# Three more modifier weight pieces have their block sums prepared in DRAM, and the residual transfer goes in two halves per batch

## The edit

The pieces ("A", 9), ("C", 9) and ("D", 8) of both layers are added to those whose sums are prepared in DRAM: 7 copies and 5 adding transfers for each piece and layer. Those of layer 0 are prepared during slots 1 to 6 of round 0, those of layer 1 during rounds 0 and 1. In each round they are then loaded with their sums, 896 KB each where 512 KB were loaded before, and GpSimd's twelve additions on them drop out of the turn. The batches of layer 1 move to other slots. The transfer that adds `pc` to `xs` goes as two halves for each batch, each issued after its own last addition.

```diff
@@ -149,6 +149,11 @@
 def seven(n):
 
     return CH <= n < SLOTS - 1
+
+
+def summed_up(n):
+
+    return n == CH or n > CH + 1
 
 
 def amid(n):
@@ -270,7 +275,7 @@
 for piece_key, stage_at in PIECES:
 
     both = (stage_at, stage_at + 1) if piece_key[1] == "E" else (stage_at,)
-    stage_loads[stage_at] += 2 if piece_key[1] in ("A", "C") and piece_key[2] >= CH else 1
+    stage_loads[stage_at] += 2 if piece_key[1] in ("A", "C") and summed_up(piece_key[2]) else 1
     STAGE_NTH[piece_key] = stage_loads[stage_at]
     STAGE_FREE[piece_key] = max(LAST_OP[stage_held[at][-1]] if stage_held[at] else N_FOLD for at in both)
     for at in both:
@@ -279,26 +284,27 @@
 SUMMED = []
 for sum_r in range(ROUNDS):
     SUMMED += [(sum_r, "A", CH), (sum_r, "C", CH)]
-    for sum_n in range(CH + 1, SLOTS):
-        down_first = sum_n > CH + 1
-        SUMMED += [(sum_r, "A", sum_n), (sum_r, *(("D", sum_n - 1) if down_first else ("C", sum_n))),
-                   (sum_r, *(("C", sum_n) if down_first else ("D", sum_n - 1)))]
+    for sum_n in range(CH + 2, SLOTS):
+        SUMMED += [(sum_r, "A", sum_n), (sum_r, "D", sum_n - 1), (sum_r, "C", sum_n)]
 SUM_AT = {key: 4 * n for n, key in enumerate(SUMMED)}
 
 
+
 PIECES_READY = (("A", 1), ("E", 1), ("A", 2), ("A", 3), ("E", 3), ("A", 4), ("A", 5), ("E", 5), ("A", 6), ("A", 7))
+LATE = (("A", CH + 1), ("C", CH + 1), ("D", CH))
 BATCHES_READY = [[(0, *piece) for piece in PIECES_READY[first:last]] for first, last in ((0, 2), (2, 5), (5, 8), (8, 10))]
 EARLY = len(BATCHES_READY)
-BATCHES_READY += [[(1, *piece)] for piece in PIECES_READY]
+BATCHES_READY += [[(0, *piece)] for piece in LATE] + [[(1, *piece)] for piece in PIECES_READY + LATE]
 READY_IN = {piece: n for n, batch in enumerate(BATCHES_READY) for piece in batch}
-BATCH_AT = {(r, CH + n): EARLY + r * len(PIECES_READY) // 2 + n for r in range(2) for n in range(len(PIECES_READY) // 2)}
+BATCH_SLOTS = [(0, 1), (0, 2), (0, 4)] + [(0, CH + n) for n in range(6)] + [(1, 2)] + [(1, CH + n) for n in range(6)]
+BATCH_AT = {slot: EARLY + n for n, slot in enumerate(BATCH_SLOTS)}
 COPIES = 7
 PLAIN_RING = {"P": 4, "A0": 0, "A1": 4, "U0": 8, "U1": 14, "d0": 0, "d1": 4, "u0": 8, "u1": 14}
 
 
 def build(nc, x_t, codes, roles, fold_w, cms_w, mod_w, ada_w, vecs, avecs, out):
     folded = nc.dram_tensor("folded", (FOLDS, 2, P, PIECE), F32, kind="Internal").ap()
-    ready_up = nc.dram_tensor("ready_up", (LAYERS, CH, STAGE_BLOCKS, P, BLK), F32, kind="Internal").ap()
+    ready_up = nc.dram_tensor("ready_up", (LAYERS, CH + 3, STAGE_BLOCKS, P, BLK), F32, kind="Internal").ap()
     ready_pair = nc.dram_tensor("ready_pair", (LAYERS, PAIRS, STAGE_BLOCKS, P, 2 * BLK), F32, kind="Internal").ap()
     x_mid = nc.dram_tensor("x_mid", (2, P, GROUP, KT, T), F32, kind="Internal").ap()
     ctx = ExitStack()
@@ -453,7 +459,9 @@
 
             if kind == "E":
                 return ready_pair[layer, n // 2, :, :, :], PAIR_AT
-            return ready_up[layer, n, :, :, :], UP_AT
+            if kind == "D":
+                return ready_up[layer, CH + 2, :, :, :], DOWN_AT
+            return ready_up[layer, 0 if kind == "C" else n, :, :, :], UP_AT
 
         def plain_down_at(r, n, b, m):
 
@@ -582,12 +590,15 @@
                 for layer, kind, n in BATCHES_READY[batch]:
                     to, at = ready_piece(layer, kind, n)
                     for block, m, k in ((A11, 0, 0), (A12, 0, 1), (S4, 0, 1), (S1, 1, 0), (S3, 1, 0), (S2, 1, 1), (A22, 1, 1)):
-                        if kind == "E":
-                            src = cms_w[2 * (layer * CH + n - 1 + k) + 1, :, :].rearrange("p (k m n) -> p k m n", k=2, m=2)
+                        if kind in ("D", "E"):
+                            src = mod_w[3 * (layer * CH + n - CH) + 2, :, :] if kind == "D" else cms_w[2 * (layer * CH + n - 1 + k) + 1, :, :]
+                            src = src.rearrange("p (k m n) -> p k m n", k=2, m=2)
+                            src = src[:, k:k + 1, :, :] if kind == "D" else src
                         else:
-                            src = cms_w[2 * (layer * CH + n), :, :].rearrange("p (k m n) -> p k m n", k=4, m=2)
+                            src = cms_w[2 * (layer * CH + n), :, :] if n < CH else mod_w[3 * (layer * CH + n - CH) + "AC".index(kind), :, :]
+                            src = src.rearrange("p (k m n) -> p k m n", k=4, m=2)
                             src = src[:, 2 * k:2 * k + 2, :, :]
-                        sp.dma_start(to[at[block], :, :].rearrange("p (k n) -> p k n", k=2), src[:, :, m, :]).then_inc(copied[batch], 16)
+                        sp.dma_start(to[at[block], :, :].rearrange("p (k n) -> p k n", k=src.shape[1]), src[:, :, m, :]).then_inc(copied[batch], 16)
 
             def load_attend(r):
                 layer = r // 2
@@ -598,8 +609,8 @@
 
             def load_up(r, n, part="A"):
                 layer = r // 2
-                if n < CH:
-                    load_ready((r, "A", n))
+                if not summed_up(n):
+                    load_ready((r, part, n))
                 else:
                     load((r, part, n), mod_w[3 * (layer * CH + n - CH) + "AC".index(part), :, :])
 
@@ -607,6 +618,8 @@
                 layer = r // 2
                 if n < CH:
                     load((r, "D", n), cms_w[2 * (layer * CH + n) + 1, :, :])
+                elif n == CH:
+                    load_ready((r, "D", n))
                 else:
                     load((r, "D", n), mod_w[3 * (layer * CH + n - CH) + 2, :, :])
 
@@ -733,6 +746,13 @@
                         pool.dma_start(rows(w, at[block]), rows(w, at[S3]), accum_op=ALU.add,
                                        max_dma_last_dim=8192).then_inc(prepared[batch], 16)
 
+            def sum_ahead(r, n):
+
+                if (r, n - 2) in BATCH_AT:
+                    sum_twice(BATCH_AT[r, n - 2])
+                if (r, n - 1) in BATCH_AT:
+                    sum_once(BATCH_AT[r, n - 1])
+
             def hidden_sum(r, n, blk):
 
                 if blk == T1:
@@ -779,8 +799,9 @@
                         pool.wait_ge(x_in, 16)
                     else:
                         pool.wait_ge(x_res, 16 * r)
-                pool.wait_ge(added, added_at(r, CH - 1, b, KT - 1))
-                pool.dma_start(xs[:, b, :, :], pc[:, b, :, :], accum_op=ALU.add).then_inc(res_added[b], 16)
+                for m in (0, 2):
+                    pool.wait_ge(added, added_at(r, CH - 1, b, m + 1))
+                    pool.dma_start(xs[:, b, m:m + 2, :], pc[:, b, m:m + 2, :], accum_op=ALU.add).then_inc(res_added[b], 16)
 
             for batch in range(EARLY):
                 sum_once(batch)
@@ -793,33 +814,32 @@
                     if n % 2 and paired(n):
                         pair_sum(r, i, T1, 0)
                         pair_sum(r, i, T1, 1)
+                        sum_ahead(r, n)
                         for j in range(2):
                             pair_sum(r, i, T3, j)
                             pair_sum(r, i, T2, j)
                     elif n % 2 == 0:
                         pair_sum(r, i - 1, T4, 0)
                         pair_sum(r, i - 1, T4, 1)
+                        sum_ahead(r, n)
                 sums((r, "A", CH))
                 sums((r, "C", CH))
                 residual(r, 0)
                 for n in range(CH, SLOTS - 1):
                     if n > CH:
                         hidden_sum(r, n - 1, T4)
-                    sums((r, "A", n + 1))
                     if n == CH:
                         residual(r, 1)
-                        sums((r, "C", n + 1))
-                    sums((r, "D", n))
-                    if n > CH:
+                    else:
+                        sums((r, "A", n + 1))
+                        sums((r, "D", n))
                         sums((r, "C", n + 1))
                     hidden_sum(r, n, T1)
                     hidden_sum(r, n, T3)
                     hidden_sum(r, n, T2)
-                    if (r, n - 2) in BATCH_AT:
-                        sum_twice(BATCH_AT[r, n - 2])
-                    if (r, n - 1) in BATCH_AT:
-                        sum_once(BATCH_AT[r, n - 1])
+                    sum_ahead(r, n)
                 hidden_sum(r, SLOTS - 2, T4)
+                sum_ahead(r, SLOTS - 1)
 
 
         @block.tensor
@@ -1357,10 +1377,10 @@
                 act.wait_ge(cms_t, t0 + CMS_T[T2])
                 operand_hi(vc, T2, raw[:, 2:4, :], cms_hi)
                 act.wait_ge(cms_t, t0 + CMS_T[T3])
-                act.wait_ge(res_added[0], 16 * (r + 1))
+                act.wait_ge(res_added[0], 32 * (r + 1))
                 operand_hi(vc, T3, raw[:, 0:2, :], cms_hi)
                 act.wait_ge(cms_t, t0 + CMS_T[T4])
-                act.wait_ge(res_added[1], 16 * (r + 1))
+                act.wait_ge(res_added[1], 32 * (r + 1))
                 act.wait_ge(cms_lo, r * BUILDS + BUILT[B22])
                 operand_hi(vc, T4, raw[:, 2:4, :], cms_hi)
 
@@ -1822,7 +1842,7 @@
                 elif n > CH:
```

(2 more changed lines are left out.)

## The computation

```python
attn_out = softmax((x @ Wq) @ (x @ Wk).T * scale) @ (x @ Wv) @ Wp + bp
cms_out  = gelu(attn_out @ cW1 + cb1) @ cW2 + cb2 + one_hot(target_codes)
concat   = [attn_out, cms_out]
modifier = gelu(concat @ mW1 + mb1) @ mW2 + mb2
out      = clip(x + cms_out + modifier, 0, 1)
# then per batch: y = out + gelu(out @ Wd + bd) @ Wu + bu; layernorm(y) * gamma + beta
```

## The kernel as it stood

| what | before |
|---|---|
| median of 3 runs | 2130.74 us (2130.68 to 2132.3) |
| profiled execution's own time | 2130.36 us |
| its span | 2128.4 us |
| TensorE matmul busy | 2076.7 us, 98% |
| VectorE busy | 1617.5 us, 76% |
| ScalarE busy | 1095.2 us, 51% |
| GpSimd busy | 742.0 us, 35% |
| share of TensorE in the chain that ended last | 81% |
| share of VectorE in that chain | 12% |
| GpSimd sums on staged pieces (four groups of 92) | 338.4 us |
| granted TensorE clock, as a share of full speed | 0.998 |

### Its profile

One profiled execution on the slowest core, in us unless ns is written; L12 is line 12 of the kernel. 1 busy time (PEld: TensorE's weight loads), 2 busy tenths in 40 slices (PEclk: granted clock), 3 DMA queues, 4 the chain that ended last, 5 costly groups with the idle time before them and its releaser, 6 DMA issues.

```text
span 2128.4 us, 24934 instructions
## 1 busy us (share of the span) xinstructions
PE 2076.7 (98%) x9112; PEld 1695.8 (80%) x9112; DVE 1617.5 (76%) x1927; ACT 1095.2 (51%) x1623; POOL 742.0 (35%) x704
## 2 busy tenths in 40 slices
PE   8999999999999999999999999999999999999997
PEld 6888887888787887888887888788888888778884
DVE  4358878777867878877776887977686888887676
ACT  5256635454447654544553755544444666354444
POOL 1243336663002234766100232655400042455520
PEclk9999999999999999999999999999999999999999
DMA  8892243443212323443303222312130323321211
GB/s 299 236 233 85 96 116 93 118 108 88 104 67 82 122 74 88 125 120 89 119 26 131 87 70 83 74 60 60 48 121 6 144 73 108 85 60 50 60 60 40
DMA packets 170984, 207.77 MB, mean 98 GB/s; under 512 B 9152, under 2 KB 135616, under 8 KB 166864
## 3 DMA queue, kind: packets, MB, share of 16 engines
q1 hardware_dynamic: 164448, 174.35, 25.1%
q0 software_dynamic: 5184, 25.54, 6.6%
q10 hardware_dynamic: 1232, 6.29, 0.8%
HBM read 185.18 MB, written 53.48 MB: 112 GB/s over the span
## 4 chain that ended last, share of the span: by engine, by line
PE 81%; DVE 12%; ACT 3%; issue 3%; DMA 2%; SPq 0%; ACTq 0%; DVEq 0%
PE bank L832 27%; PE bank L834 27%; PE bank L833 27%; DVE ring L1678 2%; DVE vc L1720 2%; DMA fold_staging<-fold_w 1%; DVE pc L1845 1%; ACT ring L1233 1%; DVE lsum L2123 1%; DVE xa L1715 1%; DVE pc L1947 1%; ACT raw L1376 1%; PE bank L1201 0%; DVE xs L2128 0%; DVE xs L2081 0%
## 5 line engine op out<-in xcount | busy, mean ns | idle before, releaser
L1678 DVE TENSOR_TENSOR ring<-stage,ring 128x1024 fp32r<-128x1024 f32 (+1 forms) x288 | 362.5, 1270 | 93.1 <-ACT ring L1233 92.7
L832 PE MATMUL bank<-xa,ring 128*128 128x512 f32 x1016 | 396.7, 390 | 4.3 <-DVE xs L2081 2.1
L833 PE MATMUL bank<-xa,ring 128*128 128x512 f32 x1016 | 395.4, 389 | 0.0
L834 PE MATMUL bank<-xa,ring 128*128 128x512 f32 x1016 | 395.4, 389 | 0.0
L1233 ACT ACTIVATE ring<-stage 128x1024 fp32r<-128x1024 f32 (+1 forms) x288 | 271.4, 963 | 116.1 <-PE bank L834 66.0
L832 PE MATMUL bank<-ph_hi,ring 128*128 128x512 f32 x808 | 317.5, 393 | 6.2 <-issue 2.3
L834 PE MATMUL bank<-ph_hi,ring 128*128 128x512 f32 x808 | 314.6, 389 | 0.0
L833 PE MATMUL bank<-ph_lo,ring 128*128 128x512 f32 x808 | 314.5, 389 | 0.0
L832 PE MATMUL bank<-vc,ring 128*128 128x512 f32 x704 | 275.7, 392 | 9.8 <-DVE ring L1678 6.1
L833 PE MATMUL bank<-vc,ring 128*128 128x512 f32 x704 | 274.1, 389 | 0.0
L834 PE MATMUL bank<-vc,ring 128*128 128x512 f32 x704 | 274.1, 389 | 0.0
(11 more groups left out here) (185 smaller groups left out, 3668.7 us busy)
## 6 DMA issues: line engine op xcount, KB each, us to landing
stage<-mod_w SPq DMA_DIRECT2D x128, 256.0 KB, 3.4
stage<-ready_up SPq DMA_DIRECT2D x28, 896.0 KB, 5.1
stage_pair<-ready_pair SPq DMA_DIRECT2D x12, 1792.0 KB, 9.6
stage<-mod_w SPq DMA_DIRECT2D x32, 512.0 KB, 5.1
ready_up<-cms_w SPq DMA_DIRECT2D x98, 128.0 KB, 3.7
ready_pair<-cms_w SPq DMA_DIRECT2D x42, 256.0 KB, 5.0
ready_up<-ready_up POOLq DMA_DIRECT2D x70, 128.0 KB, 5.2
fold_staging<-fold_w SPq DMA_DIRECT2D x16, 512.0 KB, 5.3
```

Of the source, the lines that this page charges most:

```text
L832: pe.matmul(dst, lh, rh, start=start and n == 0, stop=False, skip_group_check=not start)
L833: pe.matmul(dst, lh, rl, start=False, stop=False, skip_group_check=not start)
L834: done = pe.matmul(dst, ll, rh, start=False, stop=n == last, skip_group_check=not start)
L1678: dve.tensor_tensor(ring_part(key, 1), staged(key), f32(ring_part(key, 0)), ALU.subtract).then_inc(w_lo, 1)
```

## Expected

VectorE was taken to set the pace at the four turns, with TensorE able to gain only its idle time. Savings of 2.6 us for rounds 0 and 3 each and 1.2 for 1 and 2 each, 7.6 in all, gave 2123.1 us, range 2117 to 2130.

## Measured

Change in run time: -0.30%.

| | before | after |
|---|---|---|
| median of 8 runs each | 2132.34 us (2130.68 to 2133.32) | 2125.43 us (2124.33 to 2126.76) |
| ratio, with its 95% interval | | 0.9970 (0.9961 to 0.9978) |
| profiled execution's own time | 2130.36 us | 2125.54 us |
| its span | 2128.4 us | 2123.9 us |

The kernel became faster by 6.9 us, or 0.30%. The forecast was 2123.1 us, in the range of 2117 to 2130 us. One execution of the kernel before, among those beside the last two experiments, took 7471 us and is left out of every comparison.

The account below looks back on a forecast made before the run.

Parts of the forecast that it names:

- VectorE sets the pace at the turn and GpSimd slows it: Turn from cms to the modifier: TensorE runs dry behind VectorE, whose 128x1024 builds take 1.76 us at the median, 1.22 fastest.
- the 2.45 us of the forecast: Turn of round 0: time that would do for the two builds taking 4.69 us beside GpSimd's sums.
- Some 5 us of VectorE time a turn: Between the last down products and T4, about eight large VectorE steps get back some 5 us a turn.
- the 0.5 us for each step outside the pair: Large VectorE steps before T4: one pair gets back 2.2 us, the others about 0.5 us each.
- TensorE can gain only its idle time: Four windows at the turns: TensorE's gain is limited to idle time of 1.90, 2.42, 2.55 and 3.45 us, 10.3 together.
- The wait for T3 goes wholly: TensorE's first wait at the turn goes; part of those for slot 9's split weights stays; 7.6 us gained in all.
- T4 still waits for the residual: At the turn, operand T4 waits for residual transfers, 9.0 us at the median, now sharing queues with larger loads.
- The other side: Round 0 preparation holds up GpSimd or loads, residual 3 us later each turn: TensorE stalls 15 us, about 2138 us; slower 0.08.

Follow-up runs that it names:

- the last two experiments: Changed kernel with GpSimd's descriptor scratch raised from 1024 to 2048 bytes, 2122.09 us; changed kernel with whole residual transfers and the third load held behind them, 2113.31 us.

## Review

### Why the prediction was right, and what its sum missed

**What the time is made of.** The main cause of the measured gain of 6.9 us (0.30%) is VectorE's time at the turn from cms to the modifier: its twelve builds of 128x1024 from `pc` fell from a median of 1.76 to 1.22 us once GpSimd summed no staged pieces beside them. With those sums merely left out of the kernel before, all else as it was, it took 2117.3 us against 2130.9, so the freed VectorE is worth 13.6 us, not 6.9. The change keeps half of that. The other half went to one wait: operand T4 overwrites the second batch's `pc` and so has to wait for the transfer that adds it to the residual. ScalarE waits 24.8 us for these transfers over four turns, where before no wait for them stood in its profile and with the sums merely left out it waited 15.7. Most of the loss comes with the larger loads: with whole transfers and the prepared pieces the kernel took 2122.8 us, 5.6 us more than with the sums left out, in the same set of runs. With the second batch's transfer left out of the changed kernel it took 2112.9 us.

**VectorE sets the pace at the turn and GpSimd slows it.** Right. The first pair of builds fell from 4.69 to 2.36 us, near the 2.45 us of the forecast. Beside the sums the steps of the two engines had taken turns in lockstep, as the trace of the kernel before shows in round 0:

```profile
313.68 2.92 DVE L2041 SCALAR_TENSOR_TENSOR raw<-raw,pc 128x1024 f32<-128x1024 f32 x1
...
318.20 1.75 DVE L2047 TENSOR_TENSOR raw<-pc 128x1024 f32<-128x1024 f32 x1
319.88 1.76 DVE L1720 TENSOR_TENSOR vc<-raw,vc 128x1024 fp32r<-128x1024 f32 x1
321.68 1.65 DVE L2051 SCALAR_TENSOR_TENSOR raw<-raw,pc 128x1024 f32<-128x1024 f32 x1
323.36 3.31 DVE L1720 TENSOR_TENSOR vc<-raw,vc 128x1024 fp32r<-128x1024 f32 x2
```

```profile
318.84 1.72 POOL L708 TENSOR_TENSOR stage<-stage 128x256 f32<-128x256 f32 x1
320.52 1.72 POOL L709 TENSOR_TENSOR stage<-stage 128x256 f32<-128x256 f32 x1
322.32 1.59 POOL L711 TENSOR_TENSOR stage<-stage 128x256 f32<-128x256 f32 x1
323.99 1.60 POOL L713 TENSOR_TENSOR stage<-stage 128x256 f32<-128x256 f32 x1
```

The Trainium skill, "SBUF — State Buffer", section "Who interferes with whom", says that a VectorE instruction with two SBUF inputs contends with a GpSimd instruction that reads SBUF, under an exclusive lock; this trace agrees, with 1.68 to 1.80 us from one start of VectorE to the next beside the sums and 1.14 to 1.26 us without them.

**Some 5 us of VectorE time a turn.** Right in kind, a little low: T3 was ready 5.8 us sooner in round 0 by the clock, though the turn began 0.7 us later, so 6.5 us. The term that was too small is the 0.5 us for each step outside the pair: the one at 313.68 had taken 2.92 us, and gave back 1.7.

**TensorE can gain only its idle time, 10.3 us in four windows of 10 to 20 us behind the turns.** This step failed. With the second batch's transfer left out, the matmuls behind the four turns gained 16.8 us on those ahead of them. The windows left out other stretches with waits: in round 0 a wait of 1.5 us stands at 331.8 us, behind the window's end at 330. And part of what TensorE loses is no idle time in the profile: the first matmul behind a late weight or operand is written down as busy for 0.50 us instead of 0.39, and the next one starts 0.33 us behind it instead of 0.23.

```profile
325.05 0.50 PE L832 MATMUL bank<-vc,ring 128*128 128x512 f32 x1 [1.68 <-DVE vc L1720]
```

With whole transfers and the third of the larger loads held back until the second batch's transfer had landed, TensorE's busy time itself was 2072.0 us, against 2076.7 before, for the same 9112 matmuls.

**The wait for T3 goes wholly, part of the later ones stays: 2.6 us in rounds 0 and 3, 1.2 us in rounds 1 and 2, 7.6 us in all.** The wait for T3, 1.7 us in rounds 0 and 3 each, did go wholly. But TensorE now waited for T4 instead, 0.70 us in round 0, and the 1.5 us wait for the split weights of slot 9 stayed. In the trace the matmuls behind the turns of rounds 0 to 3 gained 1.3, -0.2, 1.0 and 3.2 us on those ahead, 5.2 us in all. Round 1 gained nothing: TensorE had not waited for T4 there before, and now waited 0.52 us for it. That the sum came out near the measured 6.9 us is in good part luck, as two of its terms were too small and their errors cancelled: what was to be had (16.8 us, not 10.3) and what would be kept back (11.6 us, not 2.7).

**T4 still waits for the residual, which shares the queues with larger loads.** Right as a mechanism, and mis-sized. In the kernel before the second batch's transfer had landed 0.1 to 2.6 us ahead of the time at which ScalarE came to T4, and so cost nothing; with VectorE some 6 us faster it is late in every turn. With the third load held back until the second batch's transfer had landed, on top of whole transfers, that transfer took 7.3 to 9.1 us instead of 9.9 to 11.6, and the kernel 2113.3 us instead of 2122.8. In rounds 0 and 1 copies that prepare later pieces moved back with the load. The Trainium skill, "DMA: Bandwidth & Descriptors", section "Issuing engines are not separate DMA queues", says that transfers started by different engines run on the same 16 DMA engines and interleave; this agrees with it, as SyncE's loads lengthened GpSimd's transfer.

**The halved transfers.** The prediction gave them no price. The fourth half was issued 4.2 to 4.6 us after its data was ready, in each turn only when the second half had landed. Whole transfers in place of the halves gave 2122.8 us, and the halves with twice the room for GpSimd's descriptors 2122.1 us, both some 3 us under the change's 2125.4. As these are three sets of runs, the gains say it better: 8.1 and 10.3 us against 6.9, so that for whole transfers the difference is not clear of noise. By themselves the halves bring little: put into the kernel before, they made it 0.12% faster (interval 0.02 to 0.21%), in its trace by holding GpSimd's sums back from VectorE.

**The other side.** The prediction's way to a slower kernel was that preparing pieces in round 0 holds up other work, and that a residual delayed by 3 us a turn costs 15 us. Preparing more pieces in round 0 cost nothing that can be told from noise: ahead of the first turn the traces of all kernels lie within 1.7 us of the one before, on both sides, whether they prepare more pieces or not. The delay did appear: with whole transfers the second batch's took 0.9, 1.1, 2.3 and 3.2 us longer in rounds 0 to 3 than with the sums left out and loads of 512 KB. Between those two kernels lie 5.6 us, not 15.

What stays open: whether the wide spread with the halves alone (2123 to 2131 us) comes from the landing times of the transfers; how the 9.5 us that holding the third load back brings split in rounds 0 and 1 between the load and the copies that moved back with it; and what decides in which turn a half transfer is held.

### What to carry to other kernels

When work leaves an engine that sets the pace, list every other thing that the next steps wait for and work out when it would be ready; here the residual's transfer had landed just in time before (in round 1 by 0.1 us), and became the limit as soon as VectorE was 6 us faster. Moving arithmetic into prepared DRAM data makes loads larger (896 for 512 KB), and these compete with whatever small transfer the critical path waits for: queue the loads that are not needed yet behind it, which, with copies that moved back too, was worth more (9.5 us) than the change itself (6.9). Cutting a transfer into halves can make its end later instead of sooner: here the last half was not issued until an earlier one had landed, and twice the room for GpSimd's descriptors removed that in three turns of four.

### What the runs showed of the hardware that was not expected

- A transfer that GpSimd issues can stand in its queue with its data ready: 4.4 us in round 0, until 0.3 to 0.4 us after an earlier one has landed. The profile calls it "issue". With GpSimd's scratch space for descriptors raised from 1024 to 2048 bytes a partition the delay went in three turns of four. A second whole transfer of 1 MB was never held behind the first, and of four halves the fourth always was, so the room does not go by bytes alone. It does not go by the number in flight alone either: with the second batch's transfer left out, the second of two halves was held in round 3, until 0.4 us after the first had landed, and in no other round.
- The time from issue to landing of the same 1 MB adding transfer ranged from 7.3 us (third load held back) to 11.6 us (beside three loads of 896 KB).
- Removing a wait of TensorE gave back more than its idle time: of the 16.9 us by which the span with whole transfers and the third load held back is shorter than before, 12.2 us were idle time of TensorE and 4.7 us were written down as busy.
